# Gated scan with differential attention: the tail reordered, softmax offsets on GpSimd, TensorE's fillers cut and spread

## The edit

Four things are altered. VectorE makes the last x1 before it copies the last three values, and two more PSUM banks let those values be projected without a wait for a copy. The softmax offsets of quarters 1 to 3 go to GpSimd. VectorE's loop over the quarters does total, reciprocal and normalisation of a quarter ahead of the shift of the next, and each transposition at the end of its own turn. The fillers are 128 columns wide instead of 512, four times as many (24 for 6, 4 for 1), one is put ahead of each of 29 value projections, and the three of the tail, still 512 wide, stand behind a wait for the last gate.

```diff
-    WARM_X, WARM_W, WARM_GATE, WARM_STEP, WARM_TAIL = 6, 1, 1, 1, 3
+    WARM_X, WARM_W, WARM_GATE, WARM_SETUP, WARM_STEP, WARM_TAIL = 24, 4, 4, 4, 1, 3
...
-        ps_q_first, ps_q_last = bank[4][:, 0:B], bank[0][:, 0:B]
-        ps_v_of = {T - 2: bank[4][:, 0:D + 1], T - 1: bank[7][:, 0:D + 1]}
+        ps_q_first, ps_q_last = bank[4][:, 0:B], bank[1][:, 0:B]
+        ps_v_of = {T - 3: bank[4][:, 0:D + 1], T - 2: bank[0][:, 0:D + 1], T - 1: bank[7][:, 0:D + 1]}
...
+            def offset(c):                                   # GpSimd
+                pool.wait_ge(max_ready, c + 1)
+                pool.wait_ge(off_ready, c)
+                pool.tensor_tensor(rows(s_top, c), rows(s_max, c), rows(row_term, c), ALU.add).then_inc(top_ready, 1)
+                pool.wait_ge(top_ready, c + 1)
+                pool.tensor_tensor(rows(s_off, c), rows(row_term, c), rows(s_top, c), ALU.subtract
+                                   ).then_inc(off_ready, 1)
+
+            pool.wait_ge(row_ready, 3)
+            offset(1)
             for c in range(NCH):
+                if 1 <= c < NCH - 1:
+                    offset(c + 1)
                 pool.wait_ge(p_ready, c + 1)
...
-            for t in range(T - V_LAG, T - 1):
-                keep_v(t)
             for c in range(CH):
                 dve.wait_ge(h_ready[c], T)
             dve.tensor_tensor(x1T[:, T - 1, :], zT[:, T - 1, :], hT[:, T - 1, :], ALU.add).then_inc(x1_last_ready, 1)
-            keep_v(T - 1)
+            for t in range(T - V_LAG, T):
+                keep_v(t)
...
             maximum(0)
-            offset(0)
+            first_offset()
             shift(0)
             maximum(1)
             for c in range(NCH):
-                if c + 1 < NCH:
-                    offset(c + 1)
                 total(c)
+                invert(c)
+                normalise(c)
                 if c + 1 < NCH:
                     shift(c + 1)
-                invert(c)
-                normalise(c)
                 if c + 2 < NCH:
                     maximum(c + 2)
-                if c + 1 < NCH:
-                    turn(c)
-            turn(NCH - 1)
+                turn(c)
...
-            def keep_warm(times, to=bank[7]):
+            def keep_warm(times, to=bank[7], width=P):
                 for _ in range(times):
-                    pe.matmul(to[:, :], one[:, 0:P], one, start=True, stop=True)
+                    pe.matmul(to[:, 0:width], one[:, 0:P], one[:, 0:width], start=True, stop=True)
...
-                elif t < T - 2:
+                elif t < T - 3:
                     pe.wait_ge(v_kept, t)
+                if t < T - V_LAG:
+                    keep_warm(WARM_STEP, bank[5][:, 2 * P:3 * P])
                 pe.matmul(ps_v_of.get(t, ps_v), x1T[:, t, :], wv_sb[:, D:2 * D + 1], start=True, stop=True
...
-                    keep_warm(WARM_STEP, bank[3])            # in steps 0 and 1, two places
+                    keep_warm(WARM_SETUP, bank[3])
...
             project_v(T - 2)
-            keep_warm(WARM_TAIL, bank[2])
+            pe.wait_ge(th_ready[CH - 1], T)
+            keep_warm(WARM_TAIL, bank[2], BANK)
+            pe.wait_ge(th_ready[0], T)
             project_q(T - 1, 1, ps_q_last)
...
             pe.wait_ge(v_kept, T)
+            scores(1)
             residual(1)
-            scores(1)
             residual(2)
```

More of the change, by code:

```diff
@@ L468, in maximum, with first_offset @@
                 dve.tensor_reduce(rows(s_max, c), scores(c), AX.X, ALU.max).then_inc(max_ready, 1)
-            def offset(c):
-                dve.wait_ge(max_ready, c + 1)
+            def first_offset():
+                dve.wait_ge(max_ready, 1)
                 dve.wait_ge(row_ready, 3)
-                dve.tensor_tensor(rows(s_top, c), rows(s_max, c), rows(row_term, c), ALU.add).then_inc(top_ready, 1)
-                dve.wait_ge(top_ready, c + 1)
-                dve.tensor_tensor(rows(s_off, c), rows(row_term, c), rows(s_top, c), ALU.subtract
+                dve.tensor_tensor(rows(s_top, 0), rows(s_max, 0), rows(row_term, 0), ALU.add).then_inc(top_ready, 1)
+                dve.wait_ge(top_ready, 1)
+                dve.tensor_tensor(rows(s_off, 0), rows(row_term, 0), rows(s_top, 0), ALU.subtract
                                   ).then_inc(off_ready, 1)
@@ L623, in _ @@
                 if t == 1:
-                    keep_warm(WARM_STEP, bank[4])
+                    keep_warm(WARM_SETUP, bank[4])
                 if t == 2:
```

## The program it belongs to

```python
def step(h, z_t):                                  # h starts as cond, z_t = x[:, t]
    gate = sigmoid(h @ Wh.T + z_t @ Wz.T + b)
    h_new = tanh(h * (1 - leak_alpha) + gate * z_t)
    return h_new, h_new
x = x + scan(step)                                 # x1: [128, 32, 128]

# X1e = cond, the same row for all steps; s = 128 ** -0.5
A1 = (X1e @ Wq1 + bq1) @ (X1e @ Wk1 + bk1).T * s
A2 = (x @ Wq2 + bq2) @ (x @ Wk2 + bk2).T * s
V  = concat([X1e, x]) @ Wv + bv
x  = x + (softmax(A2) - alpha * softmax(A1)) @ V
```

## Where the time went without the edit

| | |
|---|---|
| time, median of 3 runs | 84.28 us |
| profiled execution | 84.56 us, span 82.8 us |
| PE busy | 73.4 us (89%), 929 matmuls |
| DVE / ACT / POOL busy | 57.4 / 48.6 / 33.6 us |
| chain that ended last | PE 67%, issue 12%, DMA 4%, SyncE's queue 4%, DVE 3%, ACT 3%, POOL 2% |
| end of the scan (last state written) | 58.70 us |
| first scores, first output matmuls | 61.54 us, 67.44 us |

### One profiled run, no edit

One profiled execution on the slowest core, in us unless ns is written; L12 is line 12 of the kernel. 1 busy time (PEld: TensorE's weight loads), 2 busy tenths in 40 slices (PEclk: granted clock), 3 DMA queues, 4 the chain that ended last, 5 costly groups with the idle time before them and its releaser, 6 DMA issues.

```text
span 82.8 us, 2660 instructions
## 1 busy us (share of the span) xinstructions
PE 73.4 (89%) x929; PEld 60.8 (73%) x930; DVE 57.4 (69%) x279; ACT 48.6 (59%) x194; POOL 33.6 (41%) x82
## 2 busy tenths in 40 slices
PE   6998996899999999999999999999589794999920
PEld 2477895888988988988988889877558673777810
DVE  0366778487699889878878878878446977664040
ACT  4156667478687787787787787786442203540210
POOL 6802465444646466466456456556110022220000
PEclk9999999999999999999999999999999999999999
DMA  0598500111511621621521111111123000366465
GB/s 12 148 223 292 151 0 0 36 33 48 175 41 33 164 58 32 168 60 37 155 61 39 38 49 41 42 51 46 35 64 56 11 8 0 119 197 198 138 209 170
DMA packets 11582, 7.11 MB, mean 86 GB/s; under 512 B 1185, under 2 KB 10658, under 8 KB 11570
## 3 DMA queue, kind: packets, MB, share of 16 engines
q1 hardware_dynamic: 11330, 6.76, 28.5%
q0 software_dynamic: 96, 0.07, 0.8%
q10 hardware_dynamic: 144, 0.13, 0.5%
HBM read 2.76 MB, written 2.10 MB: 59 GB/s over the span
## 4 chain that ended last, share of the span: by engine, by line
PE 67%; issue 12%; DMA 4%; SPq 4%; DVE 3%; ACT 3%; POOL 2%; POOLq 0%
PE bank L564 21%; PE bank L550 10%; PE bank L685 10%; PE bank L586 8%; PE bank L577 8%; DMA x_nat<-in_x_dram 4%; PE bank L543 4%; PE bank L672 3%; PE bank L555 2%; ACT hT L292 1%; ACT bank L287 1%; SPq L205 1%; POOL x_by_group L256 1%; DVE gz L397 1%; DVE bank L402 1%
## 5 line engine op out<-in xcount | busy, mean ns | idle before, releaser
L564 PE MATMUL bank<-hT,WhT 128*128 128x64 f32 x124 | 25.4, 286 | 0.6
L261 POOL TENSOR_TENSOR x1T<-zT,hT 128x128 f32<-128x128 f32 x31 | 14.1, 454 | 21.6 <-ACT hT L292 21.6
L564 PEld LDWEIGHTS bank<-hT,WhT 128*128 128x128 f32 x124 | 18.6, 189 | 5.3 <-ACT hT L292 3.5
L397 DVE SCALAR_TENSOR_TENSOR gz<-bank,zT 128x64 f32<-128x64 f32 x64 | 14.3, 224 | 7.4 <-ACT bank L287 5.2
L292 ACT ACTIVATE hT<-bank 128x64 f32<-128x64 f32 x64 | 14.3, 223 | 7.0 <-DVE bank L402 5.0
L287 ACT ACTIVATE bank<-bank 128x64 f32<-128x64 f32 x64 | 13.7, 214 | 6.1 <-PE bank L564 3.9
L298 ACT ACTIVATE q_all<-bank,qk_sb 128x128 f32<-128x128 f32 x32 | 15.1, 477 | 1.6 <-PE bank L577 1.6
L402 DVE TENSOR_TENSOR bank<-leak_h,gz 128x64 f32<-128x64 f32 x64 | 14.7, 229 | 1.1
L392 DVE TENSOR_TENSOR leak_h<-hT,leak_tile 128x64 f32<-128x64 f32 x62 | 15.2, 245 | 0.0
L256 POOL COPY x_by_group<-x1T 128x128 f32<-128x128 f32 x32 | 13.5, 421 | 4.2 <-DVE x1T L458 2.2
L550 PE MATMUL bank<-zT,WzT 128*128 128x128 f32 x64 | 14.3, 306 | 0.0
(11 more groups left out here) (90 smaller groups left out, 75.6 us busy)
## 6 DMA issues: line engine op xcount, KB each, us to landing
v_rows<-v_nat SPq DMA_DIRECT2D x32, 64.0 KB
x_nat<-in_x_dram SPq DMA_DIRECT2D x7, 256.0 KB, 3.2
out_dram<-x_nat SPq DMA_DIRECT2D x7, 256.0 KB, 2.4
x_nat<-in_x_dram SPq DMA_DIRECT2D x2, 128.0 KB, 2.9
out_dram<-x_nat SPq DMA_DIRECT2D x2, 128.0 KB, 2.3
W_sb<-in_L_cond_W_dram ACTq DMA_DIRECT2D x1, 128.0 KB, 2.8
wv_sb<-in_L_cond_Wv_dram SPq DMA_DIRECT2D x1, 128.0 KB, 3.3
wq_sb<-in_L_cond_Wq_dram SPq DMA_DIRECT2D x2, 64.0 KB, 3.1
```

The costliest lines, as they stand in the source:

```text
L397: dve.scalar_tensor_tensor(out=half(gz, c), in0=ps_th[c], scalar=1.0, in1=half(zT[:, t, :], c), op0=ALU.add, op1=ALU.mult).then_inc(gz_rea ...
L564: pe.matmul(of_step(ps_u[c], t), WhT[:, :], half(last, c), start=False, stop=True, skip_group_check=True).then_inc(u_ready[c], 1)
```

## Expected

TensorE was taken as full in the scan, then waiting for VectorE's softmax chain, then full again until the last stores. 84.28 + 0.3 (scan fillers) + 0.1 (start) - 1.8 (tail) = 82.9 us, range 81.9 to 84.4.

## On the chip

Change in run time: -1.2%.

The kernel after takes 83.22 us (median of 11 runs, 82.77 to 83.74) beside 84.28 us before (11 runs): ratio 0.988, 95% interval 0.985 to 0.991, so 1.0 us or 1.2% faster. The profiled execution took 83.21 us with a span of 81.4 us, 1.4 us less than before.

What follows compares the result with a forecast made beforehand.

Steps and rivals of the forecast that it cites:

- its largest term: Tail after the scan: earlier last x1, earlier first transposed quarter and the moved instruction-block stop together save about 1.8 us.
- x1 and its projections 0.6 us sooner: Scan's end: the three last value projections wait for no copy, so x1 and its projections come some 0.6 us sooner.
- That the fillers, by moving a block's end away from the outputs, save the stop of 1.17 us: First output matmuls: 118 more PE instructions move the block's end behind the third output group, away from the 1.17 us stop.
- The forecast's own rival, the stop only moving to another place ahead of the outputs: Scan pays all 1.7 us, stop only moves, 0.6 us is won: 85.4 us; slower by over 1% given 0.14.
- The first transposed quarter comes a further 0.3 to 0.9 us sooner: Softmax tail: VectorE finishes a quarter's probabilities before shifting the next, so the first transposed quarter comes 0.3 to 0.9 us sooner.
- The scan's 0.3 us: Scan: 29 fillers of 0.06 us, 1.7 us if nothing absorbs them, estimated to add 0.3 us.
- The reading that the fillers fall into the wait for the state: Scan: recurrent pairs' surplus of 0.21 and 0.04 us over 0.22 us is waiting for the state, and takes in the fillers.
- The start's 0.1 us: Kernel's start: fillers keep their columns but are cut into four; 0.1 us added for their number.
- 0.4 us was booked: Added time ahead of the tail: 0.3 us for the scan's fillers and 0.1 us for the start's.

## Review

### Why the time was forecast about right and its largest term was not

The forecast was 82.9 us, the time 83.22 us. The direction and the size held; the bookkeeping behind them did not. Two terms in what follows: fillers are matmuls whose result nobody reads, and a stop on issue is idle time of TensorE in which it waits for nothing that the profile shows, read as the wait for its next block of instructions.

**The main cause is the last x1 made ahead of the last value copies, with the PSUM banks that let the last values be projected without waiting for copies; in short, the early x1.** Put into the kernel before by itself, this took 83.62 us beside 84.54 us, ratio 0.991 (0.988 to 0.995), against 0.988 (0.985 to 0.991) for the whole change. The order of VectorE and the banks were not tried apart, and the whole change was not tried without them. Nearest to that come two kernels that both have the new fillers and the old softmax order: with the early x1, its banks and the second scores ahead of the second residual 83.53 us, without them 85.12 us. The forecast had x1 and its projections 0.6 us sooner. In every kernel with this edit the scores start 2.41 or 2.42 us after the scan's end, in every kernel without it 2.84 us: 0.42 us. What goes with it is worth more than 0.42 us: with this edit alone the stop in the first output group ended 10.01 us after the scan, before 10.98 us. That TensorE reaches its instruction blocks sooner, and so gets the next ones sooner, is the likely reason; what calls for a block was not found.

**That the fillers, by moving a block's end away from the outputs, save the stop of 1.17 us is the step that failed.** The block's end was read rightly: between one stop and the next before there are 29 + 4 + 64 + 31 = 128 matmuls, each with its weight load, and 59 more matmuls moved the end out of the first output groups to the fourth scores. But the 1.17 us was not the place's alone to give back. With the fillers put into the kernel before by themselves, the stops stood in the second and fourth scores, 0.89 and 1.02 us instead of 0.48 and 1.17 us, the outputs started at 69.11 us beside 67.44 us, and the kernel took 85.12 us, ratio 1.010. TensorE was through the first two output groups 12.03 us after the scan's end, before 12.07 us; a stop taken away at one place was waited out at another. The forecast's own rival, the stop only moving to another place ahead of the outputs, is what the fillers do when they come alone.

Beside the early x1 the place did count. TensorE was through these groups 9.79 us after the scan's end with all of the change, 10.42 us without its fillers, and 11.26 us with the 40 narrow fillers of the start replaced by 10 wide ones of the same columns, which put stops of 0.44 and 0.96 us back. But in these profiles the scan ended 0.64 us later with the fillers than without (59.45 beside 58.81 us), so on top of the early x1 they neither gained nor cost anything that was resolved: all of the change without them took 83.48 us, ratio 0.989.

**"The first transposed quarter comes a further 0.3 to 0.9 us sooner" brought no time by itself.** The new order of VectorE and GpSimd alone took 84.50 us beside 84.54 us, ratio 1.000 (0.998 to 1.003), and all of the change without it 83.53 us, ratio 0.990. With this order alone the outputs still stopped for 1.10 us on issue, and a sooner VectorE gained nothing. Beside the early x1 the first quarter did come 0.7 us sooner, counted from the start of the scores: 5.08 us in all of the change without the fillers, 5.76 us with the early x1 alone and in the kernel before. Those two kernels took 83.48 and 83.62 us, ratios 0.989 and 0.991, so whether the order then adds time saved is not resolved.

**The scan's 0.3 us was 0.5 us.** The reading that the fillers fall into the wait for the state held in the steady part: 25.26 us against 25.22 us for the last 16 steps. What was missed are the early steps 4, 5, 11 and 15, where they cost 0.14, 0.12, 0.19 and 0.05 us; why these steps had no room is not shown. The working behind the 0.3 us was also incomplete: two steps hold four recurrent pairs and not two (0.26, 0.33, 0.43 and 0.22 us), and 0.22 us is not the least that a pair takes, as one now takes 0.17 us. The start's 0.1 us did not show: the first gate matmul starts at 5.39 us beside 5.43 us.

So that the sum came out near is in part luck. In the two profiles the stretch from the scan's end through the first two output groups became 2.3 us shorter (12.07 to 9.79 us), where 1.8 us was booked, and the early x1 alone shortened it by 1.0 us. Against this the scan ended 0.75 us later and the last stores took 0.2 us longer, where 0.4 us was booked and nothing for the stores. These misses nearly cancel. The spans of the two profiles differ by 1.4 us and the medians by 1.1 us, as the profiled execution before was 0.3 us above its median.

### What to carry to other kernels

Where a stop on issue stands at a fixed count of matmuls, ask when the block was called for before asking where it ends: here moving the end by itself only moved the stop, and reaching the block earlier shortened it. Test the parts of a compound change alone, and the change without each part; here one part alone gives 0.9 of the 1.2%, one alone gives nothing, and one costs 1.0% alone and nothing that was resolved in company. And after changing the number of instructions look again at where the blocks end: 30 cheap matmuls fewer at the start cost about 2.4 us.

### What the runs showed of the hardware

Instruction blocks were a bound of their own. The start of a 16 KB packet of the instruction queue and TensorE's resumption lie 2.2 to 2.6 us apart at every stop of the eight profiles at which both are seen (62.36 to 65.01 us and 66.14 to 68.73 us with the fillers alone; 67.25 to 69.68 us before), and the next packet starts 1.0 to 1.7 us after TensorE resumes. So from stop to stop, 128 matmuls with their loads, it took 3.3 to 4.2 us. "Runtime: NRT & Kernel Launch" of the Trainium skill, section "Instruction fetch mechanics", says that an engine's instructions come in blocks of 16 KiB, 256 instructions, over a DMA queue of the sequencer's own; the 128 matmuls and 128 loads between stops agree. By the same section of the Trainium skill crossing a block's end is mostly hidden; in the scan no stop of this kind was seen, in the scores and outputs stops of up to 1.17 us were, and the measurement decides here.

What calls for a block is not settled. With the same fillers, the first packet of the tail started 2.4 us sooner with the early x1 (59.92 beside 62.36 us) although the scans ended within 0.04 us of each other; the value projection of step 29 started only about 1 us sooner (right behind the one at 57.87 us, beside 59.05 us).

The last stores were longer in all four kernels that have the scan's fillers: 3.2 to 4.0 us from the last copy to the end, against 3.0 us in the four without. In those four an instruction packet starts between 77.1 and 79.1 us, among the last stores; in the others none starts after 75.6 us. The rows of the DMA issues on the page of the kernel after:

```profile
out_dram<-x_nat SPq DMA_DIRECT2D x7, 256.0 KB, 2.9
...
out_dram<-x_nat SPq DMA_DIRECT2D x2, 128.0 KB, 2.5
```

Before, the medians to landing were 2.4 and 2.3 us. That the packet delays the stores is argued from this coincidence and was not tried.
